# A graph kernel's edge loop: which engine fetches and loads what, and when

**Trace summary.** One profiled execution on the slowest core, in us unless ns is written; L12 is line 12 of the kernel. 1 busy time (PEld: TensorE's weight loads), 2 busy tenths in 40 slices (PEclk: granted clock), 3 DMA queues, 4 the chain that ended last, 5 costly groups with the idle time before them and its releaser, 6 DMA issues.

```text
span 2082.7 us, 64955 instructions
## 1 busy us (share of the span) xinstructions
PE 1889.9 (91%) x17365; PEld 1600.3 (77%) x17366; DVE 1670.3 (80%) x4483; ACT 1484.2 (71%) x5244; POOL 1491.1 (72%) x1573
## 2 busy tenths in 40 slices
PE   8999898999988898999999899999999898989987
PEld 6887777777877777777878787777777777877777
DVE  6888888888888788887658888888888788888876
ACT  4777777777777777777567777777777777777775
POOL 4777777777777777777257777777777777777771
PEclk8999999999999999999989999999999999999999
DMA  6333333333333333333023333333333333333331
GB/s 187 76 76 77 76 76 76 76 76 77 75 76 77 74 77 77 76 75 77 25 73 76 77 76 75 77 75 76 77 77 75 77 77 74 78 75 78 76 74 40
DMA packets 168312, 159.70 MB, mean 77 GB/s; under 512 B 87700, under 2 KB 142089, under 8 KB 168172
## 3 DMA queue, kind: packets, MB, share of 16 engines
q0 software_dynamic: 74304, 126.91, 25.3%
q1 hardware_dynamic: 90332, 28.99, 5.8%
q10 hardware_dynamic: 3536, 2.52, 0.4%
HBM read 150.86 MB, written 6.10 MB: 75 GB/s over the span
## 4 chain that ended last, share of the span: by engine, by line
POOL 21%; issue 20%; PE 18%; DMA 14%; DVE 9%; ACT 9%; SPq 6%; DVEq 3%; POOLq 1%; ACTq 0%
POOL e_src L457 21%; DMA e_src<-ftab,idx 10%; PE PS L1039 10%; ACT msg L512 4%; ACT e_sh L505 3%; PE PS L1031 3%; SPq L319 3%; DMA idx<-src_t 3%; PE PS L1024 2%; DVE t L793 2%; DVE p L824 1%; SPq L317 1%; DVEq L724 1%; DVE hot L715 1%; PE PS L1096 1%
## 5 line engine op out<-in xcount | busy, mean ns | idle before, releaser
L457 POOL DMA_INDIRECT e_src<-ftab,idx x1548 | 1463.4, 945 | 503.9 <-issue 430.7
L1039 PEld LDWEIGHTS PS<-hot,msg 128*97 128x97 f32 x12512 | 1132.9, 170 | 260.3 <-issue 162.8
L1039 PE MATMUL PS<-hot,msg 128*97 128x97 f32 x12512 | 1193.3, 255 | 118.7 <-ACT msg L512 54.6
L512 ACT ACTIVATE msg<-p,sh 128x64 f32<-128x64 f32 x3128 | 788.9, 335 | 369.5 <-DVE p L824 357.2
L505 ACT ACTIVATE e_sh<-e_src,sh 128x160 f32<-128x160 f32 x1564 | 538.0, 417 | 4.4 <-DMA e_src<-ftab,idx 0.8
L1031 PE MATMUL PS<-w_sb,hT 64*128 64x192 f32 x3128 | 367.0, 351 | 52.5 <-DVE hT L773 47.2
L785 DVE TENSOR_TENSOR em<-e_src,PS 128x384 f32<-128x384 f32 x392 | 216.1, 551 | 228.1 <-DMA e_src<-ftab,idx 225.7
L1031 PEld LDWEIGHTS PS<-w_sb,hT 64*128 64x128 f32 x3128 | 251.1, 188 | 98.1 <-issue 63.7
L1024 PE MATMUL PS<-es,w_sb 32*128 32x256 f32 x784 | 275.5, 431 | 1.1 <-issue 0.6
L489 ACT ACTIVATE sig<-PS 128x256 f32<-128x256 f32 x392 | 146.6, 374 | 155.8 <-PE PS L1024 154.1
L773 DVE SCALAR_TENSOR_TENSOR hT<-PS,sig 128x256 f32<-128x256 f32 x392 | 163.1, 416 | 99.0 <-issue 90.9
(11 more groups left out here) (110 smaller groups left out, 414.3 us busy)
## 6 DMA issues: line engine op xcount, KB each, us to landing
e_row<-ftab SPq DMA_DIRECT2D x2048, 0.6 KB
e_src<-ftab,idx POOLq DMA_INDIRECT x1548
es<-es_t SPq DMA_DIRECT2D x196, 64.0 KB
idx<-src_t SPq DMA_DIRECT2D x196, 4.0 KB
sh<-sh_t SPq DMA_DIRECT2D x196, 16.0 KB
ftab<-FT ACTq DMA_DIRECT2D x6, 320.0 KB, 4.4
XY<-x_nodes SPq DMA_DIRECT2D x6, 320.0 KB, 7.2
ftab<-FT SPq DMA_DIRECT2D x6, 320.0 KB, 2.4
```

The costliest lines, as they stand in the source:

```text
L457: pool.indirect_dma_start(out=e_src[:, q, u, :], out_offset=None, in_=ftab, in_offset=bass.IndirectOffsetOnAxis(ap=idx[:, half, k:k + 1], ...
L512: ins = act.activation(msg[:, k, u, 1 + m, 0:S0], p1[:, k, u, :], ACT.Copy, scale=sh[:, half, k * U + u, 1 + m:2 + m])
L1039: ins = pe.matmul(s_ps(k)[:, c, 0:width], msg[:, k, u, c, :], onehot[:, u, :], start=(u == 0), stop=(u == n - 1))
```

**Starting point.**

- time, median of 3: 2087.77 us (2086.76 to 2092.08)
- profiled execution: its own time: 2084.55 us
- profiled execution: its span: 2082.7 us
- granted TensorE clock, mean: 0.976 of full speed
- TensorE matmul busy: 1889.9 us, 91%
- VectorE busy: 1670.3 us, 80%
- ScalarE busy: 1484.2 us, 71%
- GpSimd busy: 1491.1 us, 72%
- 16 DMA engines, queue of the indirect DMAs: 25.3% of their span
- 16 DMA engines, queue of the row copies and other loads: 5.8%

**Reference program.**

```python
f0 = x0 @ Wl1_0 * a * inv8                      # the node table: 64 + 3 * 32 columns
f1 = jnp.einsum('num,uv->nvm', x1, Wl1_1) * a[..., None] * inv32
h = jax.nn.silu(edge_scalars @ (Wfc1 / jnp.sqrt(jnp.float32(FC_IN))))   # radial features
w = h @ (Wfc2 / jnp.sqrt(jnp.float32(FC_H)))
e0, e1 = f0[edge_src], f1[edge_src]             # one table row per edge
sh0, sh1 = edge_attr_sh[:, :1], edge_attr_sh[:, 1:4]                    # the factors
mid0 = w0 * e0 * sh0
mid1 = w3 * jnp.einsum('eum,em->eu', e1, sh1) / jnp.sqrt(3.0)
mid2 = w1[:, :, None] * e0[:, :, None] * sh1[:, None, :]
mid3 = w2[:, :, None] * e1 * sh0[:, :, None]
n0 = smean(mid0)                                # segment sums by edge_dst, and so on
...
x = _layernorm(x + _L0_gnn_ref(...), axis=-1)
x = _layernorm(x + _L1_gnn_ref(...), axis=-1)
```

**Modification.** SyncE fetches a tile in every fourth body (12 tiles per layer) in place of every sixth (8 per layer). The 128 rows of a tile are spread over 14 of the 16 places of four bodies, 9 or 10 rows each, and their row numbers are read into 16 registers at a time in place of 8. ScalarE issues the loads of `sh` and `es`, two after the `e_sh` work of every even step. The last copy of a fetched tile also waits for `s_msg`. Pieces 0 to 2 of x are loaded as the first pieces of the table are multiplied, pieces 3 to 6 once the last piece of the table has been scaled by ScalarE.

```diff
--- before.py
+++ after.py
@@ -40,11 +40,11 @@
 NG = -(-NT // GT)
 HC = SE // 2
 
-FETCH_EVERY = 6
+FETCH_EVERY = 4
 NF = (NB - 1) // FETCH_EVERY
 
-FETCH_ROWS = 6
-FETCH_REGS = 8
+FETCH_PLACES = 4 * FETCH_EVERY - 2
+FETCH_REGS = 16
 WCOL = 256
 
 
@@ -76,6 +76,8 @@
 BATCHES = (tuple((j,) for j in range(NG)), ((0,), (1, 2), (3, 4), (5,), (6,)))
 
 BASE_AT = 3
+
+X_AHEAD = 3
 
 
 def batches_before(l, j):
@@ -309,9 +311,10 @@
 
             def fetch_rows(l, t, place):
 
-                rows = range(FETCH_ROWS * place, min(P, FETCH_ROWS * place + FETCH_ROWS))
-                if rows:
-                    sp.sem_inc(s_rowgo, 1)
+                if place >= FETCH_PLACES:
+                    return
+                rows = range(P * place // FETCH_PLACES, P * (place + 1) // FETCH_PLACES)
+                sp.sem_inc(s_rowgo, 1)
                 for p in rows:
                     if p % FETCH_REGS == 0:
                         sp.load(at_regs, row_at[0:1, ds(t * P + p, FETCH_REGS)])
@@ -321,6 +324,7 @@
             def fetched_tile(l, t, b):
 
                 sp.wait_ge(s_esh, 4 * (NB * l + b))
+                sp.wait_ge(s_msg, 4 * (NB * l + b))
                 sp.wait_ge(s_row[l], 16 * P * (t + 1))
                 sp.dma_start(e_src[:, 3, 0, :], e_row[:, :]).then_inc(s_fetched, 16)
                 sp.wait_ge(s_fetched, 16 * (NF * l + t + 1))
@@ -334,28 +338,9 @@
                         sp.sem_inc(s_free, 1)
                 sp.dma_start(idx[:, half, :], src_t[:, ds((b * 2 + half) * 2 * U, 2 * U)]).then_inc(s_idx[half], 16)
 
-            def load_sh(l, b, half, first):
-                B = NB * l + b
-                if not first:
-
-                    sp.wait_ge(s_tab, 32)
-                    sp.wait_ge(s_msg, 4 * B + 2 * half - 2)
-                    sp.wait_ge(s_n2, 4 * B + 2 * half - 2)
-                sp.dma_start(sh[:, half, :, :].rearrange("p k c -> p (k c)"),
-                             sh_t[:, ds((b * 2 + half) * 2 * U * 4, 2 * U * 4)]).then_inc(s_sh[half], 16)
-
-            def load_es(l, b, half, first):
-                B = NB * l + b
-                if not first:
-
-                    sp.wait_ge(s_h, 4 * B + 2 * half - 2)
-                sp.dma_start(es[64 * half:64 * half + 64, :], es_t[l][ds((b * 2 + half) * 64, 64), :]).then_inc(s_es[half], 16)
-
             def first_loads(l):
                 for half in range(2):
-                    load_es(l, 0, half, l == 0)
                     load_idx(l, 0, (0, 0), half, l == 0)
-                    load_sh(l, 0, half, l == 0)
                 sp.sem_inc(s_ready, 1)
 
             def layer_loads(l):
@@ -366,10 +351,8 @@
                     for i in range(FETCH_EVERY):
                         b = t * FETCH_EVERY + 1 + i
                         for half in range(2):
-                            load_es(l, b, half, False)
                             load_idx(l, b, (t, i + 1), half, False)
                             fetch_rows(l, t, 4 * i + 2 * half)
-                            load_sh(l, b, half, False)
                             if half == 1:
                                 if i == FETCH_EVERY - 1:
                                     fetched_tile(l, t, b)
@@ -381,14 +364,18 @@
                 sp.dma_start(ftab_v[:, t[0]:t[-1] + 1, :], FT[:, t[0]:t[-1] + 1, :]).then_inc(s_ftab, 16)
 
             first_loads(0)
-            sp.wait_ge(s_lohi, 1)
-            sp.dma_start(base_i[0:1, :], more[:, 0, :]).then_inc(s_tab, 16)
-            sp.dma_start(more_i[0:1, :], more[:, 1, :]).then_inc(s_tab, 16)
 
             for g in range(NG):
-                sp.wait_ge(s_f0, min(NG, 5 + g))
+                if g < X_AHEAD:
+                    sp.wait_ge(s_f0, g + 1)
+                else:
+                    sp.wait_ge(s_f0a, NG)
                 t = tiles_of(g)
                 sp.dma_start(XY[:, t[0]:t[-1] + 1, :], x_v[:, t[0]:t[-1] + 1, :]).then_inc(s_xld[g], 16)
+                if g == X_AHEAD - 1:
+                    sp.wait_ge(s_lohi, 1)
+                    sp.dma_start(base_i[0:1, :], more[:, 0, :]).then_inc(s_tab, 16)
+                    sp.dma_start(more_i[0:1, :], more[:, 1, :]).then_inc(s_tab, 16)
                 if g == BASE_AT:
                     sp.dma_start(dst_i[:, :], dst_t).then_inc(s_dst, 16)
             sp.dma_start(row_at[:, :], src_rows).then_inc(s_rowat, 16)
@@ -482,6 +469,29 @@
 
         @block.scalar
         def _(act):
+            def load_es(l, b, half):
+                act.dma_start(es[64 * half:64 * half + 64, :], es_t[l][ds((b * 2 + half) * 64, 64), :])\
+                    .then_inc(s_es[half], 16)
+
+            def load_sh(l, b, half):
+                act.dma_start(sh[:, half, :, :].rearrange("p k c -> p (k c)"),
+                              sh_t[:, ds((b * 2 + half) * 2 * U * 4, 2 * U * 4)]).then_inc(s_sh[half], 16)
+
+            def loads(l, b, half, last):
+
+
+                act.wait_ge(s_n2, 4 * (NB * l + b) + 2 * half + 1)
+                if half == 0:
+                    load_sh(l, b, 1)
+                elif not last:
+                    load_sh(l, b + 1, 0)
+                elif l == 0:
+                    load_sh(1, 0, 0)
+                if not last:
+                    load_es(l, b + 1, half)
+                elif l == 0:
+                    load_es(1, 0, half)
+
             def gate(l, T, k):
 
                 act.wait_ge(s_h, T + 1)
@@ -505,6 +515,8 @@
                         ins = act.activation(e_sh0[:, k, u, :], e_src[:, q, u, :], ACT.Copy,
                                              scale=sh[:, half, k * U + u, 0:1])
                     ins.then_inc(s_esh, 1)
+                    if k == 0:
+                        loads(l, b, half, last)
 
                     act.wait_ge(s_p1, T + 1)
                     for u in range(tiles_in(last, q)):
@@ -594,6 +606,11 @@
 
             act.wait_ge(s_const, 5)
             act.activation(sig[0:CH, 0, 0:1], zero_col[:, :], ACT.Sigmoid)
+            load_es(0, 0, 0)
+            load_sh(0, 0, 0)
+            load_es(0, 0, 1)
+
+            act.sem_inc(s_n2, 1)
             act.wait_ge(s_attr, 16)
             for g in range(NG):
                 act.wait_ge(s_f0, g + 1)
@@ -1073,7 +1090,7 @@
                     if not (last and q >= 2):
                         hidden(l, T + 2, (q + 2) % 4, B + (q + 2) // 4)
                     pe.wait_ge(s_msg, T + 1)
-                    pe.wait_ge(s_n2, T + 1)
+                    pe.wait_ge(s_n2, T + 1 + 1)
 
                     pe.wait_ge(s_acc, (NS + 2) * l + s + AHEAD)
                     sums(k, hot[:, k, :, :], WIN, n).then_inc(s_scat, 1)
```

**Estimate beforehand.** The prediction took GpSimd's gathers, one every 1.25 us, to bound the edge bodies. Eight fewer gave 2087.8 - 10.0 = 2077.8 us, forecast as 2078 us, range 2070 to 2089, with the loads ahead of the loop counted as nothing.

**Effect.** Faster: a run takes 0.52% less time than it did.

| | before | after |
|---|---|---|
| time, median of 6 | 2087.52 us (2083.84 to 2092.08) | 2076.10 us (2073.99 to 2078.51) |
| ratio | | 0.9948, 95% interval 0.9935 to 0.9960 |
| span of the profiled execution | 2082.7 us | 2076.4 us |
| gathers of GpSimd | 1548 | 1540 |
| granted TensorE clock, mean | 0.976 | 0.975 |

What follows compares the result with a forecast made beforehand.

Steps and rivals of the forecast that it cites:

- 8 gathers less: GpSimd in the edge bodies: 1540 gathers in place of 1548, at 1.25 us each, saves 10.0 us.
- all 8 gathers lie on the path: GpSimd in the edge bodies: all of the 10.0 us saved lies on the path that sets the end.
- the consumers could run at 4.92 us a step: Edge bodies: consumers finish 16 steps per group of four bodies at 4.92 us in place of 5.00.
- SyncE's share: SyncE per group of four bodies: rows, register reads, index loads and last copy take 69 to 75 of 78.75 us.
- the rival in which SyncE becomes the limit: Edge bodies: rows at 0.53 us make a tile 80.3 us, total 2115 us; chance of slower by over 0.3%: 0.13.
- The loads ahead of the loop: Before the loop: the changed loads were counted as nothing.

**Why the prediction held, and where it missed.**

The forecast was 2078 us, faster, in a range of 2070 to 2089 us. Measured were 2076.10 us after 2087.52 us, a ratio of 0.9948 (0.9935 to 0.9960).

**The main cause is that GpSimd, which bounds the edge bodies, issues 8 gathers less, 1540 for 1548.** Each costs 1.25 us of a GpSimd that goes from one to the next, so 10.0 us were forecast. Two pairs of kernels isolate it. The first pair is this. Both kernels have ScalarE's loads and the old order ahead of the loop. With a tile fetched in every sixth body the ratio to the kernel before was 0.9995 (0.9986 to 1.0004), with one in every fourth body it was 0.9946 (0.9934 to 0.9958). The quotient is 0.9951, or 10.2 us of 2087.5, by the two intervals about 7 to 13 us; each was measured against the kernel before on its own chip. The second pair has the new order ahead of the loop: 0.9974 (0.9963 to 0.9985) with every sixth body and 0.9948 with every fourth, 5.4 us, or about 2 to 9 us. The intervals of the two pairs overlap between 7 and 9 us, so the fewer gathers carry most of the gain or all of it, and the times alone do not confirm the 10.0 exactly. The traces come closer: from the first to the last gather of each layer, both layers together, it is 1937.37 us with every sixth body and 1926.34 us with every fourth in the first pair, 11.0 us less, and 1937.14 and 1927.07 us in the second, 10.1 us less.

**That all 8 gathers lie on the path** held. GpSimd starts a gather 0.30 us after the last one ended, through both layers and in both kernels, but for eight gaps of the changed kernel and one of the kernel before, the longest 1.22 us. The Trainium skill's page "Perfetto Trace Analysis", in its section on a DMA instruction of GpSimd, says that the profile's end of such an instruction is when the last of its cores has finished writing descriptors, and not when the data have moved. By that rule the 945 ns are GpSimd's own work and would not shrink with a faster transfer. The mean is 945 to 948 ns in every profile, with the row copies issued singly or in pairs, which fits; no run here changed the transfer of a gather itself.

**That the consumers could run at 4.92 us a step** held. VectorE's waits for gathers fell only from 225.7 to 214.2 us, so they still have room. ScalarE bore the extra issuing: with its loads, the new places and the new registers, but every sixth body and the old order ahead of the loop, the ratio to the kernel before was 0.9995 (0.9986 to 1.0004).

**SyncE's share, forecast at 69 to 75 us of 78.75, was sized too low.** It filled the group of 79.0 us and waited for gathers 4 times in the whole execution, where before it waited 101 times. The parts of that group: its 128 rows stand in seven stretches of 18 or 19, which took 8.8 to 9.7 us each and 64.0 in all, with seven of their eight register reads, above the forecast 57 to 63 for all eight. The row is the larger miss: six in 2.34 us were read as 0.39 a row, but twelve without a register read take 4.90 to 5.01 us in the kernel with every sixth body, 0.41 to 0.42 a row. Each of the seven index loads behind a stretch cost 1.04 to 1.09 us from the last row to the next transfer (456.28 to 457.35), not 0.85. From the tile's last copy to the next load it was 5.6 us (429.52 to 435.16), where 5.3 were forecast, and that eighth index load with the first register read took another 1.9 (to 437.05).

The 79.0 us are nearer to the 80.3 of the rival in which SyncE becomes the limit than to the forecast. That the miss cost next to nothing was luck: the 4 to 10 us of room a group that the forecast counted on were not there. In a kernel that copies two neighbouring table rows at a time, half as many copies, and leaves out the row of every second edge of a fetched tile, SyncE waited for gathers 173 times and the ratio was 0.9934 (0.9921 to 0.9947), 2.9 us better than the changed kernel and by the intervals between 0.8 us worse and 6.7 better. Its layers took 1926.99 us against 1927.07, so in the traces of the layers the full SyncE cost 0.1 us net, although the eight longer gaps of GpSimd, some 2 us, are gone in it.

How near the edge was shows the kernel of before with every fourth body and all loads still on SyncE: 2405 us in one execution, 15% slower, with 93.0 us a group. SyncE as the limit is thus what the rest of the change prevents, the move of the loads to ScalarE above all. That kernel also reads 8 row numbers at a time in place of 16 and has nine rows to a place. By the prices read from the traces (0.84 us a read of eight, 1.2 us or more a read of 16) the reads are at most about 4 of the 14 us by which its group is longer, an estimate; what the places did no run took apart. The move of the loads gives no time by itself.

**The loads ahead of the loop, counted as nothing, brought the start 2.5 us forward.** Three profiles with the new order have their first gather at 24.98, 25.23 and 25.33 us, five with the old order, one of them slowed in its loop, at 26.10, 27.33, 27.90, 28.56 and 28.68 us, a mean difference of 2.5 us. What of it reaches the end is not settled. With a tile in every sixth body the new order took the ratio from 0.9995 to 0.9974, which by the intervals is 1.4 to 7.4 us; with every fourth it went from 0.9946 to 0.9948, which is between 4.0 us lost and 3.2 us gained. A gain of 2.5 us fits both. The cause is open too: the last pieces of x no longer run beside the last pieces of the table, but no run separated that from the other shifts of order. So the 10.9 us measured may hold some of this start beside the gathers, and that they lie so near the 10.0 forecast for the gathers alone is in part luck.

The Trainium skill, on the page "DMA: Bandwidth & Descriptors" under "Issuing engines are not separate DMA queues", says that issuing DMAs from several engines saves only the time that the issuing takes, since all run on the same 16 DMA engines. The runs agree as far as they go: moving the loads to ScalarE was worth nothing that can be measured while SyncE had room (0.9995). Where SyncE had none, the kernel without the move took 2405 us and the one with it 2079, and that difference of 326 us holds the registers and the places of the rows as well.

**What to carry to other kernels.**

From this one kernel: ask of a helper engine how long its work takes per period of the bounding engine, all of its gaps included, and not its share of a page on which it has no busy time. Read the price of its work in stretches as long as the new ones will be, since a row that seemed to cost 0.39 us cost 0.42. Shifting work to it paid about the bounding engine's price while it fit and cost 15% where it didn't, so the room has to be made first, even though making it shows no gain of its own. And two single profiles of the same kernel differed by 0.2% (spans of 2082.7 and 2087.0 us). So the sum of a small change is read from the count of instructions that left the bounding engine, and checked in repeated times on one chip.

**What the runs showed of the hardware.**

The pitch of GpSimd's gathers is not a constant of the kernel: 1.250 us over the two layers in one execution of the kernel before and 1.254 us in another, which over 1546 intervals is 5.8 us. Whether it goes with the execution or with the chip is open.

A read of 16 row numbers into registers costs SyncE 1.2 to 1.9 us: in the kernel with every sixth body twelve rows took 4.90 to 5.01 us where no read falls among them and 6.20 to 6.82 us where one does. Two such stretches (start us, length us, transfer, number of issues):

```profile
454.54 6.54 SPq L322 DMA_DIRECT2D e_row<-ftab  x12
...
464.94 4.99 SPq L322 DMA_DIRECT2D e_row<-ftab  x12
```

In the kernel before a read of eight cost 0.84 us (six rows in 3.18 us with it and in 2.34 us without).
